# Token routing of the expert layer: 16-byte slots scattered by expert, rows gathered by token id

## The edit

The routing loop is unrolled. Each group's ranks are computed within the loop: one matmul counts within the tile and a second adds the running counts of the earlier tiles. Each token gets a place `expert * 4096 + rank`, and GpSimd scatters a slot of 16 bytes for it (token id, probability, mean, reciprocal deviation) to a DRAM table with fixed room for each expert. At the end of the routing, one indirect DMA gathers the used blocks of that table, and TensorE transposes them so that ids, probabilities and moments of each expert tile stand in columns. The residual is written to DRAM (`final_rows`) during stage 8. In stage 10 GpSimd gathers the residual rows of an expert tile by token id, two passes ahead, into three sets of buffers; VectorE normalises them, and after the second matmuls it adds the scaled output to the same rows; GpSimd scatters these straight into the result. Empty slots have an id out of bounds and are skipped. The store to and loads from `expert_rows` and `expert_outputs`, ScalarE's copy of the outputs, and the whole part after stage 10 are gone.

The diff, cut to its core:

```diff
-        mr = fill.stage(fill_names(("xt", 2), "l"), NG)
-        mp = fill.stage(fill_names("rank", "count"), 1)
+        mr = fill.placed([f for g in range(NG) for f in ((f"xt0_{g}", 2 * (g % 2)), (f"xt1_{g}", 2 * (g % 2) + 1),
+                                                         (f"l_{g}", 4 + g % 2), (f"rk_{g}", 6 + g % 2))], 1)
+        mp = fill.stage(["count", "tb"], 1)
...
         @block.sync
...
                              T["w1"][e].rearrange("(k p) n -> p k n", p=P)).then_inc(w_loaded[8], 16)
-            sp.wait_ge(zeros_ready, 1)
-            xz = xs.rearrange("(p r) n -> p (r n)", p=P)
-            for i in range(5):
-                sp.dma_start(xz[:, i * 2304:(i + 1) * 2304], regionA[:, 0:2304]).then_inc(xs_cleared, 16)
-            sp.wait_ge(xs_cleared, 80)
+            sp.wait_ge(fresh_made, 2)
+            sp.dma_start(slots.rearrange("(p r) n -> p r n", p=P), FRESH).then_inc(slots_cleared, 16)
+            for g in range(NG):
+                for m in range(2):
+                    stored(sp, *((m3, f"w{m}", g + 1) if g < NG - 1 else (m3e, f"w{m}", 0)))
+                sp.dma_start(hd[g * TOK:(g + 1) * TOK, :].rearrange("(b p) d -> p b d", p=P),
+                             H[:, g * GT:(g + 1) * GT, :]).then_inc(h_stored, 16)
+            sp.wait_ge(slots_cleared, 16)
             end_stage(sp, 8)
             sp.dma_start(WROUT, T["router"].rearrange("(k p) n -> p k n", p=P)).then_inc(w_loaded[9], 16)
...
             end_stage(sp, 9)
-            for u in range(TU):
-                sp.dma_start(PX[:, u, :], xs[u * P:(u + 1) * P, :]).then_inc(x_loaded[u], 16)
-            for u in range(TU):
-                read_by_pe(sp, mex, f"ex{u}", 0)
-            with sp.Fori(0, ETILES // TU) as i:
-                for u in range(TU):
-                    read_by_pe(sp, me, f"ex{u}", i - 1)
-                    sp.dma_start(PX[:, u, :], xs[bass.ds((((i + 1) % (ETILES // TU)) * TU + u) * P, P), :]) \
-                      .then_inc(x_loaded[u], 16)
             end_stage(sp, 10)
-            with sp.Fori(0, NG) as g:
-                sp.wait_ge(out_ready.sem, out_ready.at(g, 1))
-                sp.dma_start(out[bass.ds(g * GT, GT), :, :].rearrange("b p d -> p b d"),
-                             H[:, bass.ds(g * GT, GT), :]).then_inc(out_stored, 16)
-            sp.wait_ge(out_stored, 16 * NG)
 
 
...
         @block.gpsimd
...
 
-            pool.memset(regionA[:, 0:2304], 0.0).then_inc(zeros_ready, 1)
+            pool.memset(FRESH[:, :, 0:1], NOWHERE).then_inc(fresh_made, 1)
+            pool.memset(FRESH[:, :, 1:4], 0.0).then_inc(fresh_made, 1)
             ln_rstd(pool, N_M3)
...
-            with pool.Fori(0, NG) as g:
-                ln_rstd(pool, g + (N_R + 1))
-            pool.memset(IONE, 1).then_inc(index_set, 1)
-            pool.wait_ge(index_set, 1)
-            pool.wait_ge(ranks_ready, 1)
-
-            def scatter(g, s):
-                pool.wait_ge(rows_ready, g + 1)
-                pool.tensor_tensor(INDEX3[:, s, :], POS[:, bass.ds(g * GT, GT)], IONE, ALU.mult).then_inc(index_set, 1)
-                pool.wait_ge(index_set, g + 2)
-                pool.tensor_tensor(small[:, 255:256], minus_half[:, 0:1], minus_half[:, 0:1], ALU.mult)
+
+            def scatter(g):
+                pool.wait_ge(pos3, g + 1)
                 for j in range(GT):
-                    pool.indirect_dma_start(xs, bass.IndirectOffsetOnAxis(INDEX3[:, s, j:j + 1], 0), XN[:, j, :],
-                                            None).then_inc(rows_scattered, 16)
-
-            with pool.Fori(0, NG) as g:
-                scatter(g, 0)
-            pool.wait_ge(rows_scattered, 16 * SEQS)
+                    t = g * GT + j
+                    pool.indirect_dma_start(slots, bass.IndirectOffsetOnAxis(POS[:, t:t + 1], 0), PAY[:, t, :],
+                                            None).then_inc(slots_set, 16)
+
+            for g in range(1, NG):
+                ln_rstd(pool, g + N_R)
+                if g >= 2:
+                    scatter(g - 2)
+            scatter(NG - 2)
+            scatter(NG - 1)
+            pool.wait_ge(blocks_ready, 1)
+            pool.wait_ge(slots_set, 16 * SEQS)
+            pool.indirect_dma_start(TBLS.rearrange("p a c -> p (a c)"), None, slots.rearrange("(n r) c -> n (r c)", r=P),
+                                    bass.IndirectOffsetOnAxis(BLK, 0)).then_inc(table_loaded, 16)
+            pool.wait_ge(h_stored, 16 * NG)
+            pool.wait_ge(table_kept, 1)
+            TILES3 = ETILES // TU
+
+            def fetch(i):
+                for u in range(TU):
+                    n = i * TU + u
+                    pool.indirect_dma_start(HB3[:, (i % SETS) * TU + u, :], None, hd,
+                                            bass.IndirectOffsetOnAxis(IDOUT[:, n:n + 1], 0),
+                                            bounds_check=SEQS * P - 1, oob_is_err=False).then_inc(h_gathered[i % SETS], 16)
+
+            fetch(0)
             end_stage(pool, 9)
+            fetch(1)
+            for i in range(TILES3):
+                if i + 2 < TILES3:
+                    if i:
+                        pool.wait_ge(y_scattered[(i + 2) % SETS], 16 * TU * ((i + 2) // SETS))
+                    fetch(i + 2)
+                for u in range(TU):
+                    n = i * TU + u
+                    stored(pool, me, f"eo{u}", i)
+                    pool.indirect_dma_start(out_rows, bass.IndirectOffsetOnAxis(IDOUT[:, n:n + 1], 0),
+                                            HB3[:, (i % SETS) * TU + u, :], None, bounds_check=SEQS * P - 1,
+                                            oob_is_err=False).then_inc(y_scattered[i % SETS], 16)
+            for i in range(SETS):
+                pool.wait_ge(y_scattered[i], 16 * TU * (TILES3 // SETS))
             end_stage(pool, 10)
-            for u in range(TU):
-                pool.wait_ge(y_stored[u], 16 * (ETILES // TU + 1))
-            with pool.Fori(0, NG // 2) as i:
-                for s in range(2):
-                    g = i * 2 + s
-                    pool.wait_ge(out_ready.sem, out_ready.at(g - 2, 1))
-                    pool.tensor_tensor(INDEX3[:, s, :], POS[:, bass.ds(g * GT, GT)], IONE, ALU.mult) \
-                        .then_inc(index_set2, 1)
-                    pool.wait_ge(index_set2, g + 1)
-                    pool.tensor_tensor(small[:, 255:256], minus_half[:, 0:1], minus_half[:, 0:1], ALU.mult)
-                    for j in range(GT):
-                        pool.indirect_dma_start(YB[:, s, j, :], None, ys,
-                                                bass.IndirectOffsetOnAxis(INDEX3[:, s, j:j + 1], 0)) \
-                            .then_inc(y_gathered[s], 16)
 
 
         @block.scalar
...
         @block.scalar
...
                 store_x(me, i)
-                for u in range(TU):
-                    act.wait_ge(y_stored[u], i * 16 + 16)
-                    act.activation(PEY[:, u, :], filled(act, me, f"eo{u}", i)[:, 0:D], ACT.Copy) \
-                       .then_inc(free(me, f"eo{u}"), 1)
-                    stored(act, me, f"eo{u}", i)
-                    act.dma_start(ys[bass.ds((i * TU + u) * P, P), :], PEY[:, u, :]).then_inc(y_stored[u], 16)
             end_stage(act, 10)
 
 
...
         @block.vector
...
-            with v.Fori(0, NG) as g:
-                ch.loop(g, 7, NG)
-                ch.wait()
-                nxt = (g + 1) % NG
-                read_by_pe(v, mr, "xt1", g)
-                ln_stats(v, nxt, g + (N_R + 1))
-                ln_apply(v, nxt, g + (N_R + 1))
-                step(keep_moments(nxt))
-                ps = filled(v, mr, "l", g)[:, 0:GT * EXPERTS].rearrange("p (a e) -> p a e", a=GT)
+            def norm(g):
+                if g >= 2:
+                    read_by_pe(v, mr, f"xt1_{g - 2}", 0)
+                ln_apply(v, g, g + N_R, XNS[g % 2])
+                v.tensor_copy(PAY[:, g * GT:(g + 1) * GT, 2], moments[:, :, 0])
+                step(v.tensor_copy(PAY[:, g * GT:(g + 1) * GT, 3], rstd))
+
+            def choose(g):
+                ps = filled(v, mr, f"l_{g}", 0)[:, 0:GT * EXPERTS].rearrange("p (a e) -> p a e", a=GT)
                 step(v.tensor_reduce(MXL, ps, AX.X, ALU.max))
-                v.tensor_tensor(SH, ps, by_tile(MXL), ALU.subtract).then_inc(free(mr, "l"), 1)
-                stored(v, mr, "l", g)
+                if g:
+                    v.wait_ge(exps3, g)
+                v.tensor_tensor(SH, ps, by_tile(MXL), ALU.subtract).then_inc(free(mr, f"l_{g}"), 1)
+                stored(v, mr, f"l_{g}", 0)
                 step(v.tensor_scalar(CAND, SH, 0.0, 99.0, ALU.is_lt, ALU.mult))
                 step(v.tensor_tensor(CAND, CAND, iota, ALU.add))
-                step(v.tensor_reduce(EMIN, CAND, AX.X, ALU.min))
-                ch.did(v.tensor_tensor(OH[:, bass.ds(g * GT, GT), :], iota, by_tile(EMIN), ALU.is_equal))
-                v.wait_ge(exps3.sem, exps3.at(g, 1))
```

(225 more changed lines are left out.)

53 lines of the change are left out of this document (16 added, 37 removed).

## What the kernel has to compute

```python
x = h.reshape(-1, Dd)                       # h: layer-normed residual, 4096 x 256
logits = x @ router_w                       # 14 experts
assignments = jnp.argmax(logits, axis=-1)
probs = jax.nn.softmax(logits, axis=-1)
weights = jnp.take_along_axis(probs, assignments[:, None], axis=1)[:, 0]
hid = jnp.einsum('nd,edf->nef', x, w1) + b1         # 256 -> 512
hid = jax.nn.gelu(hid, approximate=False)
all_out = jnp.einsum('nef,efd->ned', hid, w2) + b2  # 512 -> 256
sel = jnp.take_along_axis(all_out, assignments[:, None, None], axis=1)[:, 0, :]
moe_out = (sel * weights[:, None])          # added to the residual: the result
```

## The kernel as it stood

| | |
|---|---|
| time, median of 3 executions | 2794.02 us (2793.74 to 2802.58) |
| the profiled execution's own time | 2800.33 us |
| its span in the trace | 2798.5 us |
| granted TensorE clock, mean | 0.895 of full speed |
| TensorE busy over the span | 77% |
| VectorE busy over the span | 63% |
| GpSimd busy over the span | 18% |
| scatter of 128 rows to `expert_rows`, issue to landing, median | 2.4 us |
| gather of 128 rows from `expert_outputs`, issue to landing, median | 2.9 us |
| load of 128 rows from `expert_rows`, issue to landing, median | 2.1 us |

### Its profile

One profiled execution on the slowest core, in us unless ns is written; L12 is line 12 of the kernel. 1 busy time (PEld: TensorE's weight loads), 2 busy tenths in 40 slices (PEclk: granted clock), 3 DMA queues, 4 the chain that ended last, 5 costly groups with the idle time before them and its releaser, 6 DMA issues. The chain is left out here.

```text
span 2798.5 us, 36872 instructions
## 1 busy us (share of the span) xinstructions
PE 2165.8 (77%) x12174; PEld 1435.7 (51%) x12175; DVE 1751.5 (63%) x3358; ACT 800.5 (29%) x1331; POOL 504.2 (18%) x465
## 2 busy tenths in 40 slices
PE   2899986799997977258778876888879997607992
PEld 1666665466665433147446554555545554504661
DVE  2788875666664456763798987999855554621212
ACT  1455541111112354651333322122112221302220
POOL 6433000000000000000676650000000000140005
PEclk9999999999999988679887877999989999558996
DMA  2110002111010011420100000000040000211114
GB/s 53 24 24 21 5 2 68 49 31 26 20 30 1 0 68 76 150 83 1 32 1 0 0 13 23 0 0 0 0 190 0 0 0 20 87 49 57 58 62 129
DMA packets 76504, 101.63 MB, mean 36 GB/s; under 512 B 11600, under 2 KB 60138, under 8 KB 75796
## 3 DMA queue, kind: packets, MB, share of 16 engines
q1 hardware_dynamic: 62788, 79.12, 8.8%
q0 software_dynamic: 7168, 15.74, 2.1%
q10 hardware_dynamic: 6480, 5.90, 0.6%
HBM read 59.44 MB, written 32.77 MB: 33 GB/s over the span
## 5 line engine op out<-in xcount | busy, mean ns | idle before, releaser
L283 PE MATMUL ps<-work,weights_b 128*128 128x512 f32 x896 | 412.9, 616 | 30.2 <-ACT work L269 18.4
L283 PE MATMUL ps<-weights_b,work 128*128 128x256 f32 x1272 | 305.1, 394 | 23.8 <-ACT work L1169 6.4
L283 PE MATMUL ps<-work 128*128 128x352 f32 (+2 forms) x944 | 279.5, 449 | 42.8 <-ACT work L1139 25.6
L283 PEld LDWEIGHTS ps<-work,weights_b 128*128 128x128 f32 x896 | 174.7, 198 | 243.0 <-issue 219.0
L255 POOL TENSOR_TENSOR small<-small 128x4 f32<-128x4 f32 x68 | 68.7, 1011 | 1256.2 <-DVE small L244 1256.2
L283 PEld LDWEIGHTS ps<-weights_b,work 128*128 128x128 f32 x1272 | 246.6, 197 | 74.1 <-issue 20.8
L283 PEld LDWEIGHTS ps<-work 128*128 128x128 f32 (+1 forms) x944 | 179.4, 198 | 132.7 <-issue 43.7
L283 PE MATMUL ps<-work,weights_a 128*128 128x512 f32 x384 | 185.5, 643 | 14.3 <-ACT work L269 10.0
L263 PE MATMUL ps<-consts,work 128*128 128x128 f32 x576 | 95.1, 319 | 123.4 <-DVE work L249 58.0
L283 PE MATMUL ps<-weights_a,work 128*128 128x256 f32 (+1 forms) x448 | 103.1, 386 | 102.3 <-DVE work L1617 81.7
L263 PEld LDWEIGHTS ps<-consts,work 128*128 128x128 f32 x576 | 77.1, 164 | 155.4 <-issue 93.8
(11 more groups left out here) (335 smaller groups left out, 3663.4 us busy)
## 6 DMA issues: line engine op xcount, KB each, us to landing
work<-w SPq DMA_DIRECT2D x28, 512.0 KB, 8.8
raw_up<-work SPq DMA_DIRECT2D x24, 512.0 KB, 2.6
work<-raw_up SPq DMA_DIRECT2D x24, 512.0 KB, 3.4
work<-work SPq DMA_DIRECT2D x64, 130.0 KB, 2.9
weights_b<-expert_rows SPq DMA_DIRECT2D x48, 128.0 KB, 2.1
expert_rows<-weights_a SPq DMA_DIRECT2D x5, 1152.0 KB, 17.7
expert_outputs<-weights_b ACTq DMA_DIRECT2D x45, 128.0 KB, 1.7
out<-residual SPq DMA_DIRECT2D x8, 512.0 KB, 3.2
```

Source lines behind the costliest of these rows:

```text
L283: mm = pe.matmul(out_ap, w, x, start=(i == 0), stop=(i == len(pairs) - 1))
```

## Timing with the edit

The edit saved 3.8% of the run time.

The changed kernel takes 2689.63 us (median of 4 executions, 2688.49 to 2691.57) against 2796.06 us of the kernel before, timed beside it (2793.74 to 2802.58). The ratio is 0.9616, with a 95% interval of 0.9598 to 0.9635: about 106 us, or 3.8%, faster.

The account below looks back on a forecast made before the run. The prediction took the row scatter, TensorE's expert loop and the tail gathering outputs back to bound the kernel in turn. Its sum was 2794 - 70 - 50 + 17 = 2691 us; it predicted 2690 us, range 2670 to 2712.

Parts of the forecast that it names:

- Ahead of the loop: Between routing and expert loop: the loop starts near 2468 us, not 2537, some 70 us earlier.
- the last places: End of routing on VectorE: the last place was expected at about 2445 us.
- 22 us of chain: Behind the last places: slot issues 5 us, landing 2.4, table gather 4, transposes and copies 2, row gathers 7, normalisation 2.
- The rank operations: Routing loop: VectorE's extra rank operations are paid for by waits of the old loop and its dropped ninth turn.
- The expert loop: At each pass's start TensorE waits for an addition and a copy, about 1.2 us, 17 us over 14 turns.
- The six indirect DMAs per pass: Expert loop: gathers and scatters, six issues of 1.26 us, hide behind a 13.4 us pass that TensorE fills.
- The tail: After the expert loop: 53 us shrink to one addition, one scatter and its landing, about 5 us; 50 us taken off.
- The strongest way to a slower kernel: Expert loop: 15 passes each wait 7.8 us for gathers not ahead, adding 116 us, ending at 2807; chance of slower 0.03.

## Review

### Why the prediction was right

**Main cause.** The kernel is faster because GpSimd's indirect DMAs no longer stand in line with TensorE's expert loop. Ahead of the loop, 75.9 us went: the four scatters of each group now carry 16-byte slots and are issued beside the routing, where before they carried rows of 1 KB and stood behind it. Behind the loop, 44.4 us went: 32 gathers in token order, each about 1.26 us of GpSimd's time, and the pass over the result are replaced by scatters within the loop. The loop itself lost 15.0 us. The sum of the three stretches is -105.3 us; the medians differ by 106.4.

**Ahead of the loop: right, 70 us forecast, 75.9 measured.** The prediction had the last places (the tokens' row numbers in the slot table) at about 2445 us and 22 us of chain behind them. The chain took 22.6 us, and its terms fit too: 8.2 us for the last four issues and their landing (7.4 forecast), 3.3 for the table gather (4), 2.3 for transposes and copies (2), 7.0 for the row gathers (7), 1.8 for the normalisation (2).

The fit of the row gathers is in part luck. By an estimate their rows had landed some 1.5 us earlier: the last was issued at 2447.5 us, and these three took 2.8 us at most to land. VectorE was held until 2451.9 us by the barrier ahead of the loop, in which GpSimd's drain took 6.12 us; the prediction had no term for it.

The rank operations that moved into the routing loop cost it nothing that shows, as forecast: its groups follow each other about every 7.2 us in both kernels. The last places came at 2431.1 us, or 2437.9 with the 6.8 us that this execution was ahead of the one that the prediction was read from. This term was short because the prediction overlooked that the first group's statistics no longer wait for the bias loads: with that wait put back in front, the kernel took 2698.7 us instead of 2689.6 and the first row gather came 8 us later.

The overlap is the largest part that was isolated: with all 32 slot scatters issued after the routing loop, the kernel took 2729.9 us, and the loop's first gather came 34.7 us later. Another part of the old scatter's cost was the wait for its own landing and for the rows made behind it: the kernel before with two buffers of rows in place of one fell from 2794.6 to 2773.1 us, and its rounds from 8.84 to 5.57 us. That run is of the other kernel, so its 21.5 us are not to be added to the 34.7 and the 8 as if they had been measured together. What the ranks' move into the loop is worth (before, VectorE worked on them and on the tables from 2443.4 to 2459.3 us, behind the loop), less the new table gather, transposes and row gathers, was not isolated.

The slot's small size did not make it land sooner: 32 scatters of 2 KB took 3.2 us from issue to landing (median), those of 128 KB in the kernel before 2.4 us. The first eight shared the queues with the weight loads, but the 24 from 2395 us on, behind those loads, still took 3.1 us. The Trainium skill, page "DMA: Bandwidth & Descriptors", section "Anatomy of one DMA — SWDGE (gpsimd) path", puts a GpSimd DMA at about 2.0 us fixed and a term that grows with the bytes; by its fit, an estimate, 2 KB would take 2.0 us and 128 KB 2.3 us. The 2.4 us of the 128 KB agree with it; the 3.2 us of the small slots do not, and the measurement decides.

**The expert loop: right, 17 us of loss forecast, 15.0 measured.** As forecast, VectorE added the third tile's output before it wrote the next pass's first selector (the matrix that picks an expert's bias), and TensorE waited for both, 1.07 us in each of 14 turns (14.47 against 13.40 us). With each selector written right after its own tile's addition, the pass fell to 13.40 us and the kernel to 2673.9 us. The six indirect DMAs per pass, which stayed, cost TensorE no time that shows: that loop took 202.8 us in all, before 202.6.

**The tail: right in direction, 50 us forecast, 44.4 measured.** The prediction counted one addition, one scatter and its landing, 5 us; 11.2 us are left. Those three took 3.5 us (2675.2 to 2678.7 us). The term that was missed is GpSimd's drain of 7.16 us, the instruction with which it enters a barrier or the program's end: in the kernel before it ended ahead of the last stores, and now it is nearly the last thing that happens. The forecast's own figures, 53 us less 5, make 48 and not 50; its 53 us start at 2745.7 us and leave out 2.8 us between the last matmul and there, so that the round 50 came near what a full count without the drain would have given. Without the barrier after the loop the stretch stayed at 10.6 us against 10.7, since the same drain then stands at the program's end; that run's time was taken only once, and the reading is from its trace.

**The strongest way to a slower kernel did not occur.** It was that each of the 15 passes waits for its row gathers, which by the prediction would have ended at 2807 us. They are issued two passes ahead and land in 2.8 us (median); VectorE waited for one only once, 3.7 us in the first pass, and TensorE was not held up by it.

So the total, forecast at 2690 us and measured at 2689.6, was met because three terms erred by little and in part against each other: the gain ahead of the loop was 6 us larger, the loss in the loop 2 us smaller and the gain behind it 6 us smaller than forecast. The mechanism was right in all three stretches; that the total is off by less than 1 us is luck.

### What to carry to other kernels

Count what an indirect DMA costs its issuing engine, here 1.26 us whether it moves 16 bytes or 1 KB per row, and ask whether that issue time can run beside other work; that place was worth 35 us here, more than the 21.5 us that a second buffer saved the kernel before in landing waits. When an addition or a copy moves to an engine that also feeds the next pass, write the feed first: one selector behind one addition cost 15 us over 14 turns. When a tail is cut away, look for what it was hiding, here 7.16 us of drain.

### What the runs showed of the hardware that was not expected

GpSimd's drain behind indirect DMAs can be long, even though the landing of every one of them had been waited for: 7.16 us in the changed kernel, after 87 issues since the barrier ahead of the loop, and the same 7.16 us with the barrier taken out, where the drain at the program's end does it. In the kernel before, the drain behind its 32 row scatters took 2.68 us, and the one ahead of the routing stage, in a stage without indirect DMAs, 0.98 us in both kernels. What sets its length was not tried.

TensorE's granted clock had no part in the gain of these stretches: it is 0.50 to 0.52 of full speed from the routing stage to the expert loop in both kernels and 0.99 in the expert loop of both, near the lower and the higher of its two levels (1.2 and 2.4 GHz), and the first four matmuls of the loop are slow in both (3.16 us before, 3.05 after, against 1.88 later). The mean over the span rises from 0.895 to 0.912 as the stretches near the lower level, ahead of the loop and behind it, are shorter.
